# A mixture-of-experts kernel on one core: a wait for the second transfer back ahead of every indirect DMA, with new orders on all engines

## The chip, the core and the metric

The kernel runs on one core of a Trainium2 chip. A core has TensorE (PE), VectorE (DVE), ScalarE (ACT), GpSimd (POOL) and SyncE (SP); each runs its own list of instructions in order, and they meet at semaphores only. The metric is the device time of one execution in microseconds; it was 296.16 us before the change (median of three runs, 295.56 to 298.76).

## What is computed

Two layers over x of 16 x 256 rows of 128 numbers, in float32. In the reference (cut; the helpers are named as there):

```python
xn = _layernorm(x)
s = attn0(xn)     # f = xn W + b; softmax(f f^T + distance bias) f, in each of 16 batches
g = silu(ffn0(xn))  # shared SwiGLU + the best 2 of 8 experts for each row (SwiGLU, 256 wide)
x = x + s * g
xn = _layernorm(x)
s = attn1(xn)     # 16 heads, weights from column norms of xn Wqkv
g = silu(ffn1(xn))  # one of 8 experts for each batch, chosen by the batch's last row
x = x + s * g
```

The part that matters here is the routing of ffn0: each of 4096 rows goes to two of eight experts, so 8192 rows have to be sorted by expert, computed, and brought back to their places.

## The kernel before

Rows lie in 32 tiles of 128 (two tiles to a batch, four tiles to a "chunk" c = 0 to 7). Layer 0 turns the tiles (turn_in), makes features and router logits (features), the shared feed-forward part (gate, up, down) and the attention (turn_f, scores, turn_p, mix). DVE picks two experts for each row and computes where the row goes in a scratch in memory that is ordered by expert, in two groups: tiles 0 to 11 first (PE: ranks(0), DVE: best, second, positions, semaphore "places"), tiles 12 to 31 later.

**Dispatch.** GpSimd writes the rows to the scratch xs with indirect DMAs, disp(t): two for each tile, one for each of the row's experts, 64 in all (line 2386). They follow each other on GpSimd's list with nothing between. All of a group add to one semaphore, d_disp[0] or d_disp[1].

**Units.** The sorted rows are worked off in 71 units of 128 rows, four to a group. SP fetches a unit (fetch(u), line 280) into one of 16 places of XS: units 0 to 16 after the first group's dispatches (24 transfers), unit FULL = 17 and on after all 64. PE turns a group (turn_x, line 561), multiplies by the expert's weights (gate_up, line 575; down_e, line 583); ACT writes the result to one of eight YS buffers (down_e on ACT, line 1954).

**Scatter.** GpSimd sends each YS buffer back to the row's place in the scratch yc, scat(u), one indirect DMA a unit (line 2402, semaphore d_y[u % 8]). All 71 stand behind the 64 dispatches on GpSimd's list. ACT waits for scatter u - 8 before it writes YS again; SP waits for scatter u - 16 before it fetches into XS again.

**Collect.** SP brings the results back by chunks (collect(c), line 290), in three sets: chunks 0 to 2 when scatters up to unit 30 have landed, 3 to 6 at unit 62, 7 at unit 70. DVE adds them (add_results, line 1355), and layer 1 of those chunks follows (turn1, proj, heads, choose, ff_up, ff_out, spread, out1 on PE).

**Other work that the change moves.** copy_w1 (line 310) copies the second layer's first weights, 1 MB, from one place in memory to another; store_b (line 323) writes a small bias table that PE's fuse_b and DVE's fuse_b make from the weights WD; load_w2 (line 314) loads 1 MB into the space of XA and so waits for all dispatches; ends (line 333) writes zeros behind each expert's rows.

What sets the order: every engine's list is written out by hand as a sequence of such calls, with the semaphores in the helpers; the PSUM bank and the wait for its release stand in the call, as in scores(1, 4, s_hh, 1). No scheduler moves anything.

Of the kernel before, what the change touches and what calls it, by code (L numbers as in the profile page):

```python
# [22 lines left out]
NOWHERE = 1 << 20  # L23
EPS = 1e-5
# [31 lines left out]
class Tally:  # L56
# [5 lines left out]
    def up(self):  # L62
        self.n += 1
        return 1
# [6 lines left out]
def program(nc, D, out):  # L71
    with ExitStack() as ctx:
# [90 lines left out]
        d_disp = [sem(f"d_disp{g}") for g in range(2)]  # L163
# [76 lines left out]
        def _(e):  # L240
# [95 lines left out]

            copy_w1()
# [14 lines left out]
            store_b()  # L352
# [9 lines left out]
            fetch(21)  # L362
            fetch(22)
            store_w2(0)
# [5 lines left out]
            store_w2(1)  # L370
# [5 lines left out]
            store_w2(2)  # L376
# [19 lines left out]
            fetch(50)  # L396
            fetch(51)
            collect(2)
# [3 lines left out]
            fetch(55)  # L402
            fetch(56)
# [10 lines left out]
            store_w2(3)  # L414
# [20 lines left out]
            expert1(11)  # L435
            expert1(12)
            expert1(13)
            expert1(14)
            expert1(15)
            store(0)  # L440
            store(1)
# [9 lines left out]
        def _(e):  # L451
# [241 lines left out]
            gate(1, 4)  # L693
            turn_in(1, 5)
            up(0, 6)
            up(1, 7)
            features(2, 0)
            turn_in(2, 1, s_f, 1)
            features(3, 2, s_f, 2)
            turn_f(0, 3, s_sg, 1)  # L700
            gate(2, 5)
            features(4, 4, s_sg, 2)
            features(5, 6, s_hh, 1)
            turn_in(3, 0, s_f, 3)
            up(2, 7, s_hh, 2)
            down(0, 2, s_f, 4)
            features(6, 1)
            features(7, 3, s_ft, 1)
            scores(0, 4, s_f, 5)
            gate(3, 6, s_f, 6)  # L710
            up(3, 5, s_sg, 3)
            turn_f(1, 0)
            gate(4, 7, s_hh, 3)
            up(4, 2, s_sh, 1)
            ranks(0, 6, s_sg, 4)
            gate(5, 0, s_ft, 2)
            up(5, 7, s_sg, 5)
            down(1, 5)
            gate(6, 2, s_hh, 5)
            up(6, 0, s_sg, 6)  # L720
            down(2, 6, s_places, 1)
            turn_in(4, 1, s_f, 7)
            gate(7, 3, s_f, 8)
            turn_in(5, 5, s_sh, 2)
            features(8, 7)
            features(9, 2, s_sg, 7)
            up(7, 0, s_hh, 7)
            features(10, 6, s_sh, 3)
            gate(8, 1)
            up(8, 3, s_sg, 8)  # L730
            features(11, 5)
            down(3, 7, s_f, 9)
            turn_in(6, 0)
            turn_in(7, 2, s_f, 10)
            gate(9, 6, s_f, 11)
            features(12, 1, s_sg, 9)
            features(13, 5, s_f, 12)
            up(9, 3, s_hh, 9)
            features(14, 7, s_sh, 4)
            features(15, 0)  # L740
            down(4, 2)
            gate(10, 6, s_sg, 10)
            up(10, 1, s_f, 13)
            gate(11, 5, s_f, 14)
            up(11, 3)
            gate(12, 7, s_f, 15)
            gate(13, 0, s_f, 16)
            gate(14, 2, s_sh, 5)
            ranks(1, 6, s_sg, 11)
            up(12, 5, s_sg, 12)  # L750
            up(13, 7, s_sg, 13)
            down(5, 1)
# [1823 lines left out]
```

## Time and profile before

| what | value |
|---|---|
| median of three runs | 296.16 us (295.56, 296.16, 298.76) |
| the profiled execution, its own time | 294.96 us |
| its span in the profile | 292.8 us |
| mean granted TensorE clock in the span | 0.987 of full speed |
| indirect DMAs on GpSimd | 64 dispatches, 71 scatters |

The busy time of an engine is a mean over all stages. What bounds a stage is read from the engine's rows in order of time, from what its idle time waited for, and from the chain of waits that ended last. Times in the trace count from the span's start; the profiled execution takes 2.16 us more than its span.

### The profile page before, as it was taken

To read this page: it belongs to the slowest core of one execution; us is meant where nothing else is said; L and a number is where in the kernel's file an instruction comes from. 1 tells how busy PE (TensorE), PEld (TensorE's weight loads), DVE (VectorE), ACT (ScalarE), POOL (GpSimd) and SP (SyncE) were. 2 spreads that over 40 slices of the span, in tenths; PEclk is the share of its full clock that TensorE was granted. 3 is DMA by queue.
4 is the path that set the end of the run, shared out by engine and by line. 5 is a ranking of instruction groups with operands and counts; after the bars stand their busy time and mean duration, and the time that the engine had idled before them with its cause. 6 is when DMAs were issued, how large, how long until landed. Compare 5 with 4: busy or idle time off the path is not lost.

```text
span 292.8 us, 7084 instructions
## 1 busy us (share of the span) xinstructions
PE 279.7 (96%) x2038; PEld 246.8 (84%) x2038; DVE 218.9 (75%) x831; ACT 211.6 (72%) x491; POOL 145.5 (50%) x167
## 2 busy tenths in 40 slices
PE   8999999999999999599999999999999996999994
PEld 6685776588999999599999999999898775888883
DVE  4998988998968655234445899865599958789885
ACT  2895675339669853255656697986999999899981
POOL 3100777777777777777567647557233222031100
PEclk9999999999999999799999999999999999899999
DMA  6996111146411114535434743421383124240334
GB/s 205 315 379 225 36 57 48 56 121 140 117 57 55 49 57 129 176 106 151 130 96 99 232 148 83 129 73 51 138 277 82 36 74 108 72 113 0 107 101 153
DMA packets 29013, 35.00 MB, mean 120 GB/s; under 512 B 4632, under 2 KB 22178, under 8 KB 28720
## 3 DMA queue, kind: packets, MB, share of 16 engines
q1 hardware_dynamic: 24656, 26.09, 30.5%
q0 software_dynamic: 4320, 8.47, 8.5%
q8 instruction: 17, 0.28, 0.4%
q14 instruction: 20, 0.16, 0.2%
HBM read 21.93 MB, written 14.12 MB: 123 GB/s over the span
## 4 chain that ended last, share of the span: by engine, by line
PE 80%; ACT 5%; issue 4%; DMA 4%; DVE 3%; POOL 2%; POOLq 0%; ACTq 0%; DVEq 0%
PE PS L575 17%; PE PS L583 8%; PE PS L667 6%; PE PS L518 5%; PE PS L504 5%; PE PS L510 5%; PE PS L654 4%; PE PS L526 4%; PE PS L546 4%; PE PS L633 3%; PE PS L478 3%; DMA yc_scratch<-YS,XS 3%; PE PS L561 2%; PE PS L645 2%; POOL yc_scratch L2402 2%
## 5 line engine op out<-in xcount | busy, mean ns | idle before, releaser
L2402 POOL DMA_INDIRECT yc_scratch<-YS,XS x71 | 71.7, 1010 | 51.2 <-ACT YS L1954 36.8
L575 PE MATMUL PS<-XG,XT 128*128 128x128 f32 x568 | 71.9, 280 | 0.0
L575 PEld LDWEIGHTS PS<-XG,XT 128*128 128x128 f32 x568 | 68.2, 196 | 0.1
L1315 DVE COPY XT<-WE 128x512 f32 x71 | 31.2, 446 | 38.3 <-PE PS L575 35.7
L2386 POOL DMA_INDIRECT xs_scratch<-XA,POS x32 | 32.7, 1020 | 26.2 <-issue 25.9
L1947 ACT ACTIVATE EP<-PS 128x256 f32<-128x256 f32 x71 | 26.6, 387 | 25.2 <-PE PS L575 25.1
L583 PE MATMUL PS<-WE,HHE 128*128 x284 | 40.6, 278 | 3.6 <-DVE HHE L1303 3.5
L583 PEld LDWEIGHTS PS<-WE,HHE 128*128 128x128 f32 x284 | 36.2, 192 | 4.9 <-issue 4.5
L2386 POOL DMA_INDIRECT xs_scratch<-XB,POS x32 | 31.2, 976 | 9.8 <-issue 9.1
L1303 DVE TENSOR_TENSOR HHE<-EP,PS 128x256 f32<-128x256 f32 x71 | 28.6, 413 | 5.8 <-ACT EP L1947 4.9
L1954 ACT ACTIVATE YS<-PS,XS 128x128 f32<-128x128 f32 x71 | 25.9, 374 | 8.5 <-DMA yc_scratch<-YS,XS 4.8
L2395 POOL COPY XT<-C 128x256 f32<-128x256 f32 x16 | 6.4, 430 | 34.2 <-DVE C L1428 32.1
L1082 DVE TENSOR_SCALAR XA<-X,MV,RS 128x128 f32<-128x128 f32 x64 | 18.1, 349 | 0.6
L1921 ACT ACTIVATE EP<-EP,NM 128x256 f32<-128x256 f32 x32 | 15.9, 502 | 2.5 <-PE PS L536 1.9
L518 PEld LDWEIGHTS PS<-WB,EP 128*128 128x128 f32 x128 | 15.3, 192 | 2.4 <-issue 2.2
L1071 DVE BATCH_NORM_STATS2 ST<-X 128x6 f32<-128x128 f32 x64 | 13.8, 276 | 3.6 <-DMA X<-in_x 3.6
L546 PE MATMUL PS<-F,EP 128*128 128x128 f32 x128 | 16.2, 275 | 0.0
L504 PE MATMUL PS<-XT,WB 128*128 128x512 f32 x32 | 15.9, 595 | 0.0
L526 PE MATMUL PS<-FT 128*128 128x256 f32 x64 | 15.9, 381 | 0.0
L510 PE MATMUL PS<-XT,WB 128*128 128x512 f32 x32 | 15.9, 594 | 0.0
L546 PEld LDWEIGHTS PS<-F,EP 128*128 128x128 f32 x128 | 15.6, 192 | 0.2
L518 PE MATMUL PS<-WB,EP 128*128 128x128 f32 x128 | 15.7, 276 | 0.0
(219 smaller groups left out, 587.1 us busy)
## 6 DMA issues: line engine op xcount, KB each, us to landing
XS<-xs_scratch SPq DMA_DIRECT2D x71, 65.0 KB
XB<-yc_scratch SPq DMA_DIRECT2D x8, 512.0 KB, 4.4
WE<-in_we SPq DMA_DIRECT2D x1, 3072.0 KB, 15.3
X<-in_x SPq DMA_DIRECT2D x8, 256.0 KB, 5.6
out<-X SPq DMA_DIRECT2D x8, 256.0 KB, 2.2
S<-wf_scratch SPq DMA_DIRECT2D x7, 257.0 KB
XB<-wf_scratch SPq DMA_DIRECT2D x6, 257.0 KB
yc_scratch<-YS,XS POOLq DMA_INDIRECT x71, 2.7
```

Of the source, the lines that this page charges most:

```text
L504: e.matmul(PS[k][:, :], WB[:, f * 128:(f + 1) * 128], tile(XT, 4 * c, 4), start=True, stop=True).then_inc(p_g, 1)
L510: e.matmul(PS[k][:, :], WB[:, 256 + f * 128:256 + (f + 1) * 128], tile(XT, 4 * c, 4), start=True, stop=True).then_inc(p_u, 1)
L518: m = e.matmul(PS[k][:, t * 128:(t + 1) * 128], HHS[:, (2 * c + f) % 3, t * 128:(t + 1) * 128], WB[:, 512 + f * 128:512 + (f + 1) * 128], ...
L526: m = e.matmul(PS[k][:, i * 256:(i + 1) * 256], tile(FT, 2 * b + i), tile(FT, 2 * b, 2), start=True, stop=True)
L546: m = e.matmul(PS[k][:, i * 128:(i + 1) * 128], PT[:, kb, j, i * 128:(i + 1) * 128], F[:, 2 * b + j, 0:128], start=j == 0, stop=j == 1)
L575: m = e.matmul(PS[k][:, f * 128:(f + 1) * 128], WC[:, u % 4, f * 128:(f + 1) * 128], XG[:, g % 2, j * 128:(j + 1) * 128], start=True, stop ...
L583: m = e.matmul(PS[k][:, 0:128], HHE[:, u % 3, f * 128:(f + 1) * 128], WE[:, bass.ds(reg[u // 4][u % 4] + (512 + f * 128), 128)], start=f = ...
L1303: e.tensor_tensor(HHE[:, u % 3, :], SGE[:, u % 3, :], PS[k][:, 256:512], ALU.mult).then_inc(s_hhe, 1)
L1315: e.tensor_copy(WC[:, u % 4, :], WE[:, bass.ds(reg[u // 4][u % 4], 512)]).then_inc(s_wc, 1)
L1947: e.activation(SGE[:, u % 3, :], PS[k][:, 0:256], ACT.Silu, bias=0.0, scale=1.0).then_inc(s_sge, 1)
L2386: e.indirect_dma_start(out=xs, out_offset=bass.IndirectOffsetOnAxis(ap=POS[:, s, t:t + 1], axis=0), in_=T[:, t, :], in_offset=None, bounds ...
L2402: e.indirect_dma_start(out=yc, out_offset=bass.IndirectOffsetOnAxis(ap=XS[:, g % 4, j, 128:129].bitcast(U32), axis=0), in_=YS[:, u % 8, :] ...
```

## The change

Each of GpSimd's indirect DMAs now waits until the second one ahead of it has landed (DEPTH = 2). For that the dispatches count on two semaphores in turn instead of one for each group, and who waits for a group's dispatches (fetch(0), fetch(17), load_w2) waits for both. The lists of calls on all engines are new. Cut to its core, with one or two lines for each list:

```diff
+DEPTH = 2
-        d_disp = [sem(f"d_disp{g}") for g in range(2)]
+        d_disp = [sem(f"d_disp{i}") for i in range(DEPTH)]
...
+            def dispatched(tiles):
+                for i in range(DEPTH):
+                    e.wait_ge(d_disp[i], 16 * ((2 * tiles - i + DEPTH - 1) // DEPTH))
...
                 if u == 0:
                     e.wait_ge(s_experts, 1)
-                    e.wait_ge(d_disp[0], 16 * 2 * NTS[0])
+                    dispatched(4 * CA)
                 if u == FULL:
                     e.wait_ge(d_fill, 16 * (NE + 1))
-                    e.wait_ge(d_disp[1], 16 * 2 * NTS[1])
+                    dispatched(NT)
...
             def load_w2():
-                e.wait_ge(d_disp[1], 16 * 2 * NTS[1])
+                dispatched(NT)
...
+            store_b()
             copy_w1()
             ends()
...
-            store_b()
...
-                for s, T in ((0, XA), (1, XB)):
-                    e.indirect_dma_start(out=xs, out_offset=bass.IndirectOffsetOnAxis(ap=POS[:, s, t:t + 1], axis=0),
+                for n, T in ((2 * t, XA), (2 * t + 1, XB)):
+                    if n >= DEPTH:
+                        e.wait_ge(d_disp[n % DEPTH], 16 * (n // DEPTH))
+                    e.indirect_dma_start(out=xs, out_offset=bass.IndirectOffsetOnAxis(ap=POS[:, n % 2, t:t + 1], axis=0),
...
-                                         oob_is_err=False).then_inc(d_disp[g], 16)
+                                         oob_is_err=False).then_inc(d_disp[n % DEPTH], 16)
...
                 e.wait_ge(s_ys, u + 1)
+                if u >= DEPTH:
+                    p = u - DEPTH
+                    e.wait_ge(d_y[p % 8], 16 * (p // 8 + 1))
...
-            scores(1, 3, s_sg, 16)
+            scores(1, 4, s_hh, 1)
...
-            turn_x(0, 1, s_s, 2)
+            turn_x(0, 5, s_sg, 15)
```

On GpSimd, at the start of the dispatches; before (a name in brackets is the semaphore that the row waits for, under the program's name for it):

```order
L2372 COPY XB<-XA 128x4x128 [waits xa,rows3]
L2372 COPY XB<-XA 128x4x128 [waits xa] x2
L2386 DMA xs_scratch<-XA,POS 34688x130 [waits xb_copied,places,columns]
L2386 DMA xs_scratch<-XB,POS 34688x130
L2386 DMA xs_scratch<-XA,POS 34688x130
```

and now, at the same place:

```order
L2377 COPY XB<-XA 128x4x128 [waits xa,rows3]
L2377 COPY XB<-XA 128x4x128 [waits xa] x2
L2392 DMA xs_scratch<-XA,POS 34688x130 [waits xb_copied,places,columns]
L2392 DMA xs_scratch<-XB,POS 34688x130
L2392 DMA xs_scratch<-XA,POS 34688x130 [waits d_disp0]
L2392 DMA xs_scratch<-XB,POS 34688x130 [waits d_disp1]
```

From the third dispatch on each waits for a landing, and the 71 scatters likewise from the third (d_y0 to d_y7); the dispatches keep their place ahead of all scatters.

On SP, behind the first loads; before (WD are the second layer's weights, CI holds the experts' ends):

```order
L262 DMA WE<-in_we 128x6144
L263 DMA WD<-in_wd 128x809
L310 DMA wf_scratch<-in_w 1024x258
L333 TENSOR_LOAD CI [waits ends]
L335 ISA
```

and now:

```order
L263 DMA WE<-in_we 128x6144
L264 DMA WD<-in_wd 128x809
L328 DMA bf_scratch<-BS 8x384 [waits fused_bias]
L315 DMA wf_scratch<-in_w 1024x258
L338 TENSOR_LOAD CI [waits ends]
```

store_b with its wait now stands ahead of copy_w1, which had followed the loads at once.

On PE, ahead of ranks(0), the two matmuls that read BFC alone; before (L504 is gate, L510 up, L518 down, L526 scores, L495 turn_f, L478 features):

```order
L478 MATMUL PS3<-WA,XT 128x136 [waits ft,xt]
L478 MATMUL PS3<-WA,XT 128x136
L526 MATMUL PS4<-FT 128x256 [waits f,ft]
L526 MATMUL PS4<-FT 128x256
L504 MATMUL PS6<-XT,WB 128x512 [waits f,xt]
L510 MATMUL PS5<-XT,WB 128x512 [waits silu_gate]
L495 MATMUL PS0<-C,F 128x128 [waits f]
L495 MATMUL PS0<-C,F 128x128 x3
L504 MATMUL PS7<-XT,WB 128x512 [waits h_shared,xt]
L510 MATMUL PS2<-XT,WB 128x512 [waits shared_out]
L488 MATMUL PS6<-BFC 128x96 [waits silu_gate,upper,mask]
```

and now (the same functions stand five lines further down):

```order
L509 MATMUL PS0<-XT,WB 128x512 [waits xt]
L515 MATMUL PS1<-XT,WB 128x512 [waits f]
L500 MATMUL PS2<-C,F 128x128 [waits f]
L500 MATMUL PS2<-C,F 128x128 x3
L509 MATMUL PS5<-XT,WB 128x512 [waits f,xt]
L500 MATMUL PS6<-C,F 128x128 [waits f]
L500 MATMUL PS6<-C,F 128x128 x3
L509 MATMUL PS0<-XT,WB 128x512 [waits silu_gate,xt]
L509 MATMUL PS5<-XT,WB 128x512 [waits silu_gate,xt]
L493 MATMUL PS2<-BFC 128x96 [waits ft,upper,mask]
L494 MATMUL PS2<-BFC 128x96
```

In the list, turn_in(3), features(6), features(7), up(3), up(4) and down(0) stood ahead of ranks(0) and now stand behind it; scores(1), turn_f(2) and gate(5) stand ahead of it now. Further on, turn_x(0) and gate_up(0) to gate_up(2) stand ahead of most of scores and mix, and mix(13) to mix(15) ahead of gate_up(8).

## Rows read from the trace of the kernel before

**Rows 1.** The page, part 1: busy us, share of the span, instructions.
```profile
PE 279.7 (96%) x2038; PEld 246.8 (84%) x2038; DVE 218.9 (75%) x831; ACT 211.6 (72%) x491; POOL 145.5 (50%) x167
```

**Rows 2.** Windows: stretch, length, busy us of each engine, granted clock, DMA share, GB/s.
```profile
113.80:126.00 12.20, 8.67 (x63) 8.49 (x62) 3.45 (x9) 3.58 (x12) 9.22 (x9) 0.86 0.55 173
126.00:160.00 34.00, 34.00 (x303) 33.82 (x302) 15.18 (x41) 20.78 (x52) 23.68 (x25) 1.00 0.46 120
160.00:190.00 30.00, 29.89 (x266) 29.55 (x265) 26.47 (x85) 23.88 (x56) 18.70 (x19) 1.00 0.49 147
190.00:208.00 18.00, 17.86 (x155) 16.94 (x155) 10.55 (x32) 14.84 (x35) 11.37 (x12) 1.00 0.19 57
235.00:292.80 57.80, 51.19 (x347) 44.10 (x345) 45.76 (x190) 47.87 (x105) 6.81 (x17) 0.96 0.31 92
```

**Rows 3.** Timeline of POOL: start, us, what, [idle before, released by].
```profile
29.43 1.14 POOL L2386 DMA_INDIRECT xs_scratch<-XA,POS  x1 [16.76 <-issue]
30.87 1.04 POOL L2386 DMA_INDIRECT xs_scratch<-XB,POS  x1 [0.30 <-issue]
...
111.54 0.97 POOL L2386 DMA_INDIRECT xs_scratch<-XB,POS  x1 [0.30 <-issue]
112.81 0.97 POOL L2402 DMA_INDIRECT yc_scratch<-YS,XS  x1 [0.30 <-ACT YS L1954]
...
204.51 0.97 POOL L2402 DMA_INDIRECT yc_scratch<-YS,XS  x1 [0.30 <-issue]
```

**Rows 4.** Line 2386, the dispatches: from an instruction's start to its landing.
```profile
DMA to landing us min/median/max: 2.3/2.4/3.4
```

**Rows 5.** Line 2402, the scatters: all, then from 126, 160 and 190 us.
```profile
DMA to landing us min/median/max: 2.1/2.7/4.3
...
DMA to landing us min/median/max: 2.2/2.9/4.2
...
DMA to landing us min/median/max: 2.2/3.0/4.0
...
DMA to landing us min/median/max: 2.1/2.2/4.0
```

**Rows 6.** Timeline at 225 us: ACT's result and the scatter that it releases.
```profile
225.72 0.42 ACT L1954 ACTIVATE YS<-PS,XS 128x128 f32<-128x128 f32 x1
...
226.91 1.05 POOL L2402 DMA_INDIRECT yc_scratch<-YS,XS  x1 [3.43 <-ACT YS L1954]
```

**Rows 7.** Chain that ended last, 113 to 122 us: start, us, what.
```profile
114.09 5.22 DMA yc_scratch<-YS,XS
119.31 0.02 issue
119.33 0.02 ACTq L1953
```

**Rows 8.** The same chain, 204 to 216 us.
```profile
205.78 2.27 DMA yc_scratch<-YS,XS
208.05 4.04 DMA XB<-yc_scratch
...
212.12 0.69 DVE F L1355
```

**Rows 9.** DMA issues: count, size, median us from issue to landing.
```profile
wf_scratch<-in_w SPq DMA_DIRECT2D x1, 1032.0 KB, 18.2
...
WD<-in_wd SPq DMA_DIRECT2D x1, 404.5 KB, 15.5
```

**Rows 10.** Timeline of SP: start, us, what it issues.
```profile
10.61 0.44 SPq L263 DMA_DIRECT2D WD<-in_wd  x1
11.10 0.65 SPq L310 DMA_DIRECT2D wf_scratch<-in_w  x1
...
65.96 8.10 SPq L280 DMA_DIRECT2D XS<-xs_scratch  x13
...
113.84 0.34 SPq L314 DMA_DIRECT2D XA<-in_w  x1
```

**Rows 11.** Timeline: ranks and positions, the turn of units 16 to 19, gate_up.
```profile
25.19 0.21 PE L488 MATMUL PS<-BFC 128*128 128x96 bf16 x1
...
26.00 0.34 DVE L1184 TENSOR_TENSOR_SCAN XS<-ONE,PS 128x96 f32<-128x96 f32 x1
...
125.48 0.60 PE L561 MATMUL PS<-C,XS 128*128 128x128 f32 x4
...
127.26 0.94 PE L575 MATMUL PS<-XG,XT 128*128 128x128 f32 x7
...
205.66 2.94 PE L575 MATMUL PS<-XG,XT 128*128 128x128 f32 x24
```

More of the change, by code:

```diff
@@ L692, in _ @@
             gate(0, 3)
-            gate(1, 4)
+            up(0, 4)
             turn_in(1, 5)
[L695 to L724, printed above, removed]
@@ L741, in _ @@
-            down(4, 2)
[L742 to L752, printed above, removed]
-            gate(15, 3)
-            up(14, 0, s_sg, 14)
-            up(15, 2, s_sg, 15)
-            down(6, 6, s_places, 2)
@@ L836, in _ @@
-            down_e(11, 6, s_ys, 8)
-            gate_up(13, 0)
-            down_e(12, 5, s_s, 13)
-            gate_up(14, 7)
-            gate_up(15, 4, s_ys, 9)
-            down_e(13, 1, s_ys, 10)
-            down_e(14, 2, s_ys, 11)
-            turn_x(4, 3)
-            down_e(15, 6, s_ys, 12)
-            fuse(0, 0)
-            gate_up(16, 5, s_ys, 13)
-            gate_up(17, 7)
+            turn_f(0, 6)
+            gate(1, 7)
+            turn_in(2, 0)
+            features(2, 1)
+            features(3, 2)
@@ new lines, in _ @@
+            scores(0, 3, s_sg, 1)
+            features(4, 5)
+            features(5, 6)
+            scores(1, 4, s_hh, 1)
+            up(1, 7, s_sg, 2)
+            gate(2, 0)
+            up(2, 1, s_f, 3)
+            turn_f(1, 2)
+            gate(3, 5, s_f, 5)
+            turn_f(2, 6)
+            gate(4, 0, s_sg, 3)
+            gate(5, 5, s_sg, 4)
+            ranks(0, 2, s_ft, 2)
+            up(3, 6, s_ft, 3)
+            down(0, 7)
+            fuse_b(0, s_sg, 5)
+            turn_in(3, 2, s_places, 1)
@@ new lines, in _ @@
+            up(4, 7, s_sh, 1)
+            down(1, 1)
+            features(6, 6)
+            features(7, 5, s_sg, 6)
+            up(5, 0, s_fb, 1)
+            turn_in(4, 2)
+            gate(6, 7, s_hh, 5)
+            features(8, 1, s_sh, 2)
+            features(9, 6, s_f, 7)
+            down(2, 5, s_f, 8)
+            turn_in(5, 0)
+            gate(7, 2)
+            turn_in(6, 7, s_sg, 7)
+            features(10, 1, s_f, 9)
+            features(11, 6, s_f, 10)
+            turn_in(7, 5, s_sh, 3)
@@ new lines, in _ @@
+            features(12, 0)
+            features(13, 2, s_sg, 8)
+            turn_f(3, 7)
+            features(14, 1, s_f, 11)
+            features(15, 6, s_f, 12)
+            turn_f(4, 5)
+            turn_f(5, 0, s_f, 13)
+            up(6, 2, s_f, 14)
+            up(7, 7, s_ft, 4)
+            turn_f(6, 1, s_f, 15)
+            gate(8, 6, s_f, 16)
+            up(8, 5, s_ft, 5)
+            down(3, 2)
+            turn_f(7, 0, s_ft, 6)
+            gate(9, 7)
+            gate(10, 1, s_ft, 7)
@@ new lines, in _ @@
+            turn_x(0, 5, s_sg, 15)
+            up(15, 2, s_sh, 6)
+            down(7, 6)
+            scores(2, 1)
+            scores(3, 7, s_sg, 16)
+            gate_up(0, 0, s_sh, 7)
+            turn_x(1, 5)
+            gate_up(1, 2)
+            gate_up(2, 3, s_nm, 1)
+            scores(4, 6, s_sh, 8)
+            turn_x(2, 4, s_nm, 2)
+            turn_p(0, 5, s_xg, 2)
+            turn_p(1, 1, s_nm, 3)
+            scores(5, 7, s_nm, 4)
+            mix(0, 5)
+            turn_p(2, 1, s_pt, 2)
@@ new lines, in _ @@
+            gate(4, 7)
+            gate(5, 2)
+            gate(6, 3)
+            gate(7, 5)
+            turn_x(3, 6)
+            down_e(2, 1)
+            down_e(3, 4)
+            mix(15, 0)
+            down_e(4, 7)
+            down_e(5, 6)
+            gate(8, 2)
+            down_e(6, 1)
+            down_e(7, 3)
+            gate(9, 4)
+            gate(10, 5)
+            gate(11, 6)
+            down_e(8, 0)
+            gate(12, 1)
+            gate(13, 2)
+            down_e(9, 7)
```

1573 lines of the change are left out of this document (771 added, 802 removed).

## The prediction

> **What bounds the kernel now.** I read the busy row of the page first. TensorE is busy for 279.7 of 292.8 us and GpSimd for only 145.5 [rows 1], so the averages say that TensorE bounds the program. Then I read the stretches. TensorE is busy without a gap from 126 to 208 us, and the one real hole before the tail lies between 113.8 and 126: 8.67 of 12.2 us busy, at a mean granted clock of 0.86 [rows 2]. The tail after 235 us holds 51.19 of 57.8 us. So TensorE itself leaves little slack; what matters is whether anything else becomes slower than it.
>
> The candidate is GpSimd's own row in order of time. Its 64 dispatches (two per tile) start at 29.43 us and the last starts at 111.54; the first scatter follows at 112.81 [rows 3]. That is 82.11 us for 63 steps, 1.30 us a step: 0.97 us of work plus a gap of 0.30 us, and nothing waits for a landing. GpSimd is therefore a solid block for over 80 us, and units from number 17 on (FULL) cannot be fetched before its end: SP sends load_w2, which waits for the last dispatch, at 113.84 [rows 10]. The scatters queue behind it: the ring of eight YS buffers runs full, ACT waits for a scatter's landing until 119.3, and TensorE starves with it [rows 7]. So GpSimd is off the average but on the path at one place already, with no slack there. Scatter 62, the last that collect(3) needs, starts at 204.51. The chain goes from the scatters' landing to collect(3) at 208.05 and to DVE's first addition of set 1 at 212.12 [rows 8]; the program ends 80.7 us later (292.8 - 212.1).
>
> **The wait, step by step.** A transfer may now start only when the second one back has landed. A dispatch lands 2.3/2.4/3.4 us (least, median, most) after its start [rows 4], a scatter 2.1/2.7/4.3 us; by stretch the scatters' medians are 2.9 and 3.0 us from 126 to 190 and 2.2 us after that [rows 5]. To this comes the time from a semaphore to the start on GpSimd. No row of before shows a wait for a landing there, but one shows the same engine released by ACT while it stood idle: ACT ends at 225.72 + 0.42 = 226.14 and the scatter starts at 226.91, 0.77 us later [rows 6]. I take 0.77, because the wait stands in the same place in the instruction stream. The lower bound is a release that costs nothing: a sequencer that went on at the landing, as ACT's does after 0.02 us [rows 7].
>
> Two transfers thus need landing + 0.77 us, where now they need 2 x 1.27 = 2.55 us from the 0.97 and 0.30 of a step. With 2.4 us for a dispatch this is 3.17 us, over the limit by 0.62. The wait binds on nearly every transfer.
>
> The Trainium skill, "DMA: Bandwidth & Descriptors", section "Anatomy of one DMA", speaks for a smaller price: about 2.0 us fixed plus bytes / 436e3 for a transfer from GpSimd, and about 50 ns for the sequencer's dispatch. For 66.5 KB that is an estimate of 2.15 + 0.05 = 2.2 us for two, under 2.55, and by it the wait would cost nothing. The rows are 2.4 and 0.77, so the sum goes by them.
>
> **The dispatches.** The orders in front of them are new. Ahead of ranks(0) TensorE no longer runs turn_in(3), two features, up(3), up(4) and down(0), and runs scores(1), turn_f(2) and gate(5) instead. DVE has one up between the mask and positions(0) where it had two. In before ranks(0) ran at 25.19 and positions(0) began only at 26.00 [rows 11]. DVE's stats0(4), which ACT's root0(4) waits for, now lies ahead of prob(0), so the mask itself comes hardly sooner. I take 1.2 us of gain for the first dispatch, so 28.2 us; bounds 0 and 2.4 us. The last dispatch then starts near 28.2 + 31 x 3.17 + 1.3 = 127.8 and the first scatter at 28.2 + 32 x 3.17 = 129.6.
>
> SP now has store_b first, which waits for fuse_b and so for WD (landed 15.5 us after its issue at 10.61 [rows 9, 10]); copy_w1 stands behind it. Its 1 MB copy took 18.2 us from 11.10, before the dispatches [rows 9, 10]. Now it lies beside the first ones. The nearest row is the scatter beside the 1 MB load of W2, which landed after 5.22 us [rows 7], 2.8 us over 2.4. If one or two transfers are hit this costs 3 to 6 us; bounds 0 and 8. I take 3: first scatter at 132.6 instead of 112.8.
>
> **What waits behind.** Queued on GpSimd behind each waiting dispatch are all later ones and all 71 scatters. Units 0 to 15 need only the first 24 dispatches, which land near 28.2 + 11 x 3.17 + 1.3 + 2.4 + 3 = 70 us, where SP's first fetch now goes out at 65.96 [rows 10]. TensorE has turn_x(0) earlier in its order now, before scores(2), and will stand there some microseconds. That hole costs nothing of its own, because the next one is longer: everything that does not need units 16 and up fits before 121 us now, and YS has eight buffers, so ACT stops at down_e(8) until scatter 0 has landed, at about 135. The moved mix and scores work fills holes on TensorE but cannot shorten GpSimd's block. The extra mix(13) to mix(15) and fuse fill only some 4 us.
>
> **The scatters.** From then on GpSimd sets the pace, not TensorE: now the products of units 16 to 63 take TensorE from 127.26, behind their first turn, to 205.66, where unit 64 begins [rows 11]: 78.4 us for 48 units, 1.63 us each. For the scatters' landing I take 2.6 us, between the 2.2 of the quiet stretch and the 2.9 of the busy one, because fetches and scatters will come a little more thinly; bounds 2.1 and 3.0. Two scatters need 2.6 + 0.77 = 3.37 us, 1.69 each, over 1.63. Scatter 62 starts at 132.6 + 31 x 3.37 = 237.1. From its start to DVE's first addition it took 212.12 - 204.51 = 7.6 us, so set 1 starts at 244.7 instead of 212.1: 32.6 us late. TensorE cannot fill that, since its order puts work of set 0 only between units 50 and 70.
>
> The tail of 80.7 us stays, less what is ahead of it now (mix(14), mix(15), heads(1), some spread): I take 2.5 us off; bounds 0 and 5. Later landings (scatters 63 to 70, collect(7)) follow DVE's order after that addition as before.
>
> **Sum.** -1.2 + 32 x 3.17 - 83.4 (the dispatches' present 112.81 - 29.43) + 3 = +19.8 us at the first scatter; 31 x 3.37 - 91.7 (the present 204.51 - 112.81) = +12.8 us at scatter 62; -2.5 us in the tail: +30 us. Against the profiled execution's own time, 294.96 us (span 292.8 and 2.2 around it), this makes 325.0 us. That execution lay 1.2 us below the median of the runs, 296.16; I leave this within the rounding.
>
> **Rivals.**
> *TensorE carries the middle.* If scatters land in 2.2 us throughout, because only two are in flight, a pair needs 2.97 us, 1.49 each, faster than TensorE's 1.63; the scatters catch up and only the hole counts. First scatter at 129.6 without the copy's price; the group of units 16 to 19, whose turn ran at 125.48, needs scatter 3 landed and fetched again, at about 129.6 + 4.3 + 2.2 + 3.5 = 139.6: 14 us late, less some 3 us of filling: 306 us. For it: the landings after 190 us. Against it: 2.9 and 3.0 us in the middle.
> *The wait costs nothing* (the other side). If a landing releases GpSimd within 0.15 us, a pair is at most 2.55 us and the wait never binds. Then the gain of 1.2 us at the first dispatch stays, and the hole of 3.5 us at 113.8 to 126 may close in part: 292 us. It decides from landing + release = 2.55 us. This is also what the skill's figures give, as worked out above. Against it: 0.77 us.
> *Landings are slower still.* With 2.5 us for dispatches, 8 us for the copy and 3.0 us for scatters: first scatter 28.2 + 32 x 3.27 + 8 = 140.8, scatter 62 at 140.8 + 31 x 3.77 = 257.7, 53 us late: 346 us. For it: the two chains of landings are tied by the 1.27 us between neighbours, so one late landing can delay both.
>
> **Chances.** Forecast (311 to 342) 0.70, TensorE carries the middle 0.12, slower still 0.10, the wait costs nothing 0.08. The range of 8 in 10 reaches from 305 to 342 us. A measurement of this kernel tells about 1% from no change. The last case is split: faster by over 1% 0.05, within 1% 0.04 (with some luck of the first kind); slower 0.91.
>
> **What would show it.** In the changed kernel GpSimd's dispatch rows should show idle time before each, released by the DMA, of about 0.6 us, and a step of 1.55 to 1.65 us; starts should lie 0.77 us behind the landing of the second one back. The first scatter should lie near 130 us, scatter 62 near 237, DVE's first addition of set 1 near 245, and TensorE idle over 35 us, most of it between 63 and 141. A release of under 0.2 us, or a step still at 1.3 us, would make the prediction wrong at its root; a first scatter near 130 with an end near 306 would say that the scatter pace was mis-sized.

## The result and the profile after

The changed kernel takes 341.91 us (median of ten runs, 338.55 to 346.00), the kernel before 296.83 us (ten runs, 294.34 to 298.76). The ratio is 1.1495, with a 95% interval of 1.1444 to 1.1546: 15% slower, some 44 us. Some executions of a kernel run slower than its others; the ratios, here and below, are taken without them, the medians with them. The forecast was 325.0 us with a range of 305 to 342, so the direction was right, the size fell short by 17 us, and the measured time lies 0.1 us inside the range. The profiled execution of the changed kernel took 343.40 us, its span 341.2 us, against a forecast span of 322.8. That execution lies 1.5 us above the median, and 18.4 us of span have to be explained.

The page of the changed kernel, part 1 (busy us, share, instructions), answers to [rows 1]:

```profile
PE 295.4 (87%) x2038; PEld 255.8 (75%) x2038; DVE 220.7 (65%) x831; ACT 212.9 (62%) x491; POOL 146.0 (43%) x167
```

No engine has more instructions than before and GpSimd is busy for 0.5 us more, but the span has grown by 48.4 us: most of that time went into waiting. TensorE's busy time grew by 15.7 us with the same 2038 matmuls. Its windows (stretch; length; busy us of PE, PEld, DVE, ACT, POOL; granted clock; DMA share; GB/s) answer to [rows 2]:

```profile
72.00:138.00 66.00, 59.55 (x428) 54.32 (x427) 36.52 (x140) 38.23 (x124) 39.01 (x41) 0.95 0.21 58
148.00:193.00 45.00, 38.48 (x303) 37.44 (x304) 16.43 (x43) 21.47 (x55) 26.29 (x28) 0.92 0.35 97
193.00:215.00 22.00, 16.06 (x138) 15.36 (x137) 12.96 (x36) 10.00 (x27) 9.86 (x10) 1.00 0.44 128
256.00:265.00 9.00, 1.38 (x6) 1.38 (x7) 4.39 (x12) 2.04 (x6) 3.00 (x4) 0.70 0.77 264
```

Where TensorE ran nearly without a gap before (126 to 208 us), it now idles 6.5 us between 148 and 193 and 5.9 between 193 and 215, and then 7.6 us between 256 and 265, ahead of the tail. The mean granted clock is 0.95, 0.92 and 0.70 in three of these stretches.

The wait itself, in a quiet piece of GpSimd's timeline of the changed kernel (start, us, what, [idle before, released by]); L2392 is now the line of the dispatches:

```profile
88.41 0.97 POOL L2392 DMA_INDIRECT xs_scratch<-XB,POS  x1 [0.87 <-DMA xs_scratch<-XB,POS]
89.69 0.97 POOL L2392 DMA_INDIRECT xs_scratch<-XA,POS  x1 [0.31 <-issue]
91.47 0.97 POOL L2392 DMA_INDIRECT xs_scratch<-XB,POS  x1 [0.81 <-DMA xs_scratch<-XB,POS]
```

One step takes 1.28 us as before and the next 1.78, so a pair takes 3.06 us where [rows 3] showed 2.55. The chain that ended last shows what such a pair consists of (start, us, what):

```profile
120.45 2.28 DMA xs_scratch<-XB,POS
...
122.75 0.03 POOLq L2392
122.78 0.73 issue
123.52 0.85 POOL xs_scratch L2392
```

The dispatch lands 2.28 us after its start, and 0.79 us pass (122.73 to 123.52) before the engine begins the transfer that waited for it. That is the release that the prediction took as 0.77 us from the scatter in [rows 6] that ScalarE sets free.

But not all pairs are quiet. The first dispatches, and the scatters (line L2411) from 138 us and from 193 us on:

```profile
36.61 1.04 POOL L2392 DMA_INDIRECT xs_scratch<-XB,POS  x1 [1.34 <-DMA xs_scratch<-XB,POS]
40.95 1.12 POOL L2392 DMA_INDIRECT xs_scratch<-XA,POS  x1 [3.31 <-DMA xs_scratch<-XB,POS]
...
138.00 0.97 POOL L2411 DMA_INDIRECT yc_scratch<-YS,XS  x1 [0.30 <-issue]
...
141.06 0.97 POOL L2411 DMA_INDIRECT yc_scratch<-YS,XS  x1 [0.81 <-ACT YS L1959]
145.40 0.97 POOL L2411 DMA_INDIRECT yc_scratch<-YS,XS  x1 [3.37 <-ACT YS L1959]
...
196.01 0.97 POOL L2411 DMA_INDIRECT yc_scratch<-YS,XS  x1 [1.14 <-ACT YS L1959]
200.27 1.44 POOL L2411 DMA_INDIRECT yc_scratch<-YS,XS  x1 [3.28 <-DMA yc_scratch<-YS,XS]
202.01 0.97 POOL L2411 DMA_INDIRECT yc_scratch<-YS,XS  x1 [0.30 <-issue]
205.71 0.97 POOL L2411 DMA_INDIRECT yc_scratch<-YS,XS  x1 [2.73 <-DMA yc_scratch<-YS,XS]
206.99 0.97 POOL L2411 DMA_INDIRECT yc_scratch<-YS,XS  x1 [0.30 <-issue]
210.76 0.97 POOL L2411 DMA_INDIRECT yc_scratch<-YS,XS  x1 [2.80 <-DMA yc_scratch<-YS,XS]
```

Five steps (from one start to the next) take 4.34, 4.34, 4.26, 3.70 and 3.77 us. (The row at 145.40 names ACT as its releaser, but the result that it sends had been there for over ten microseconds. It is scatter 3 and waits for scatter 1, which by the chain below lands at 139.27 + 5.30 = 144.57; ScalarE was released by the same landing.) SyncE's timeline (start, us, what it issues) has a large transfer just ahead of each: the copy of W1, the load of W2, and three collects of 512 KB:

```profile
32.78 0.65 SPq L315 DMA_DIRECT2D wf_scratch<-in_w  x1
...
139.06 0.34 SPq L319 DMA_DIRECT2D XA<-in_w  x1
...
193.76 0.38 SPq L295 DMA_DIRECT2D XB<-yc_scratch  x1
...
200.37 0.43 SPq L295 DMA_DIRECT2D XB<-yc_scratch  x1
...
205.47 0.43 SPq L295 DMA_DIRECT2D XB<-yc_scratch  x1
```

In the chain that ended last (start, us, what) the scatters beside these land after 5.30, 5.54, 4.62 and 4.23 us, where the median landing of all 71 is 2.3. The last two rows of this excerpt answer to [rows 8]:

```profile
139.27 5.30 DMA yc_scratch<-YS,XS
...
193.91 5.54 DMA yc_scratch<-YS,XS
...
200.27 4.62 DMA yc_scratch<-YS,XS
...
205.71 4.23 DMA yc_scratch<-YS,XS
...
253.98 2.20 DMA yc_scratch<-YS,XS
...
260.50 0.69 DVE F L1360
```

Scatter 62 starts at 253.98 us (204.51 before), DVE's first addition of set 1 runs at 260.50 (212.12 before), and the program ends 80.7 us after it, as before.

Not all of the way from 138 to 254 us goes from landing to landing. The same chain also has stretches in which it runs through the fetch of a unit, TensorE's products and ScalarE's result, among them this one:

```profile
214.53 1.82 DMA XS<-xs_scratch
...
223.73 1.79 PE PS L580 x16
```

These stretches (147.7 to 157.2, 159.8 to 166.7, 175.6 to 183.2 and 214.3 to 229.7 us) are some 39 of the 116 us.

### The profile page after: what moved, and what is told of

The parts are those of the page before. It is cut to its first block, busy times and chain, and to the rows that moved or that the text cites. A ratio compares the mean times of both kernels' runs of the same rounds, so it can differ in the third digit from the quotient of the medians.

```text
span 341.2 us, 7149 instructions
## 1 busy us (share of the span) xinstructions
PE 295.4 (87%) x2038; PEld 255.8 (75%) x2038; DVE 220.7 (65%) x831; ACT 212.9 (62%) x491; POOL 146.0 (43%) x167
## 4 chain that ended last, share of the span: by engine, by line
DMA 36%; PE 31%; issue 16%; POOL 7%; DVE 4%; ACT 4%; POOLq 1%; SPq 0%; ACTq 0%; DVEq 0%
DMA xs_scratch<-XB,POS 14%; DMA yc_scratch<-YS,XS 13%; DMA xs_scratch<-XA,POS 6%; PE PS L580 5%; PE PS L672 5%; PE PS L659 5%; POOL xs_scratch L2392 4%; POOL yc_scratch L2411 4%; PE PS L588 3%; PE PS L638 2%; DMA XS<-xs_scratch 2%; PE PS L460 2%; PE PS L650 2%; PE PS L615 2%; PE PS L609 1%
## 5 line engine op out<-in xcount | busy, mean ns | idle before, releaser
L2411 POOL DMA_INDIRECT yc_scratch<-YS,XS x71 | 73.7, 1038 | 65.4 <-ACT YS L1959 33.0
L580 PE MATMUL PS<-XG,XT 128*128 128x128 f32 x568 | 74.3, 282 | 2.7 <-ACT XG L1943 2.7
L580 PEld LDWEIGHTS PS<-XG,XT 128*128 128x128 f32 x568 | 70.1, 198 | 4.0 <-ACT XG L1943 3.7
L588 PE MATMUL PS<-WE,HHE 128*128 x284 | 42.4, 285 | 11.1 <-DVE HHE L1308 11.1
L2392 POOL DMA_INDIRECT xs_scratch<-XA,POS x32 | 31.7, 990 | 32.5 <-DVE POS L1209 14.3
L2392 POOL DMA_INDIRECT xs_scratch<-XB,POS x32 | 31.1, 972 | 28.7 <-DMA xs_scratch<-XB,POS 18.1
L566 PE MATMUL PS<-C,XS 128*128 128x128 f32 x71 | 11.6, 288 | 15.0 <-DMA XS<-xs_scratch 14.9
L523 PEld LDWEIGHTS PS<-WB,EP 128*128 128x128 f32 x128 | 18.3, 224 | 5.8 <-DVE EP L1123 4.0
L566 PEld LDWEIGHTS PS<-C,XS 128*128 128x128 f32 x71 | 8.2, 145 | 16.6 <-DMA XS<-xs_scratch 16.5
L1123 DVE TENSOR_TENSOR EP<-EP,PS 128x512 f32<-128x512 f32 x16 | 10.8, 682 | 14.4 <-PE PS L515 9.0
L523 PE MATMUL PS<-WB,EP 128*128 128x128 f32 x128 | 19.0, 312 | 0.8 <-DVE EP L1123 0.8
L1943 ACT ACTIVATE XG<-PS 128x512 f32<-128x512 f32 (+1 forms) x18 | 10.7, 593 | 13.3 <-PE PS L566 12.5
L1087 DVE TENSOR_SCALAR XA<-X,MV,RS 128x128 f32<-128x128 f32 x64 | 18.3, 360 | 0.6
```

The source lines that it names most:

```text
L523: m = e.matmul(PS[k][:, t * 128:(t + 1) * 128], HHS[:, (2 * c + f) % 3, t * 128:(t + 1) * 128], WB[:, 512 + f * 128:512 + (f + 1) * 128], ...
L566: m = e.transpose(PS[k][:, j * 128:(j + 1) * 128], XS[:, g % 4, j, 0:128], ident)
L580: m = e.matmul(PS[k][:, f * 128:(f + 1) * 128], WC[:, u % 4, f * 128:(f + 1) * 128], XG[:, g % 2, j * 128:(j + 1) * 128], start=True, stop ...
L588: m = e.matmul(PS[k][:, 0:128], HHE[:, u % 3, f * 128:(f + 1) * 128], WE[:, bass.ds(reg[u // 4][u % 4] + (512 + f * 128), 128)], start=f = ...
L1087: m = e.tensor_scalar(XA[:, t, 0:128], X[:, t, :], MV[:, t, 0:1], RS[:, t:t + 1], ALU.subtract, ALU.mult)
L2392: e.indirect_dma_start(out=xs, out_offset=bass.IndirectOffsetOnAxis(ap=POS[:, n % 2, t:t + 1], axis=0), in_=T[:, t, :], in_offset=None, bo ...
```

## The experiments

Each ratio is to the kernel before, measured on the same chip; what a kernel costs in us below is its ratio's excess over 1 times 296.5 us. The theory was that the price of a transfer is landing plus some 0.8 us, two at a time, and that the new orders matter little; the rivals stand with each run. Times that are read from GpSimd's rows come from the profiled execution of each kernel.

**The new orders without the wait.** The changed kernel without its two waits:

```diff
                 for n, T in ((2 * t, XA), (2 * t + 1, XB)):
-                    if n >= DEPTH:
-                        e.wait_ge(d_disp[n % DEPTH], 16 * (n // DEPTH))
...
-                if u >= DEPTH:
-                    p = u - DEPTH
-                    e.wait_ge(d_y[p % 8], 16 * (p // 8 + 1))
```

The dispatches count by group again, as in the kernel before, on one semaphore each.

> The changed kernel's orders with both waits taken out (the dispatches count on one semaphore for each group again). Theory: the wait is the whole cost, by landing plus release; without it the dispatches step at 1.27 to 1.30 us again, the first scatter starts near 111.5 us, and the time is 290 to 298 us. Rival (the new orders cost a part, through the weights' copy beside the dispatches, the earlier first units and the later mix): 305 us or more, with the first scatter still near 112.

Measured: 305.68 us, ratio 1.0315 (1.0250 to 1.0379). The theory fell, the rival's time came: the orders alone cost 9 us. But the first scatter, which both had near 112, starts at 118.98, and GpSimd's timeline of this kernel shows why:

```profile
118.98 0.97 POOL L2406 DMA_INDIRECT yc_scratch<-YS,XS  x1 [8.76 <-ACT YS L1959]
```

The dispatches run at 1.29 us a step on the mean and the last starts at 109.24, 2 us earlier than before, but then GpSimd stands 8.76 us for the first result: down_e(0), which ran at 99.87 us in the kernel before, runs at 117.08 here, since scores, turn_p and mix of the attention stand ahead of it. These lists of calls suit a GpSimd that comes out of its dispatches at 138; for one that comes out at 110 they bring the first result late.

**The wait with the old orders.** The kernel before with the two waits, DEPTH = 2 and the two semaphores, all lists of calls as in the kernel before.

> The orders of before with both waits put in. Theory: the same steps as in the changed kernel, 1.7 us a dispatch and 1.85 us a scatter, so the first scatter near 138 to 140, scatter 62 near 255, and 340 to 350 us. Rival (the new orders cost a part): under 325 us. Second rival (the new orders are what makes the wait bearable): over 355 us.

Measured: 352.29 us, ratio 1.1779 (1.1691 to 1.1867). Its times alone are used here. By the ratio it takes 349 us, inside the theory's 340 to 350. The wait alone costs 53 us; the wait and the new orders together cost 44 us. So the orders, which cost 9 us without the wait, win 8 us with it: (1.1779 - 1.1495) x 296.5 = 8.4, give or take 3 by the two intervals.

**The wait ahead of the dispatches alone, and ahead of the scatters alone**, with the new orders. The first leaves out the wait of the scatters (the last three lines of the diff above), the second that of the dispatches (its first two).

> The changed kernel with the wait at the dispatches alone; the scatters run free. Theory: the first scatter at about 138 us as in the changed kernel, then scatters at 1.3 us until they catch up with TensorE; the turn of units 16 to 19 some 20 us later than before, all of which stays: 314 to 321 us. Rival (the scatters alone set the end, the dispatches' delay is taken in by units that wait anyway): under 305 us.

> The changed kernel with the wait at the scatters alone; the dispatches run free. Theory: first scatter at about 111.5 us, then 1.85 us each, scatter 62 near 226 instead of 204.5, and 314 to 321 us; this and the run with the wait at the dispatches alone add up to the whole. Rival (TensorE carries the middle, at 1.63 us a unit, and a scatter's late landing is hidden by eight buffers): under 305 us.

Measured: 315.82 us, ratio 1.0657 (1.0570 to 1.0743), and 321.39 us, 1.0845 (1.0765 to 1.0924). The first lies in the theory's range and the second 0.4 us over it, but that the two add up to the whole fell. Over the orders alone (1.0315) the first wait costs 10 us and the second 16, but both together cost 35. The first scatter and scatter 62 in GpSimd's timeline of the kernel whose dispatches wait:

```profile
138.75 1.03 POOL L2408 DMA_INDIRECT yc_scratch<-YS,XS  x1 [0.30 <-issue]
...
229.08 0.97 POOL L2408 DMA_INDIRECT yc_scratch<-YS,XS  x1 [0.30 <-issue]
```

The same two in the timeline of the kernel whose scatters wait:

```profile
119.37 0.97 POOL L2409 DMA_INDIRECT yc_scratch<-YS,XS  x1 [8.77 <-ACT YS L1959]
...
231.56 0.97 POOL L2409 DMA_INDIRECT yc_scratch<-YS,XS  x1 [0.71 <-issue]
```

Free scatters need 90.3 us for 62 steps, 1.46 each, and catch up some of a late start: 19.8 us late at the first against the orders alone (118.98), 13.6 late at the 63rd, which starts at 215.46 there. Bound scatters need 112.2 us from an early start and 116.0 in the changed kernel (138.00 to 253.98): they catch nothing up. So at scatter 62 both waits together cost 38.5 us where the two alone cost 13.6 and 16.1: bound scatters don't win back what the dispatches lost.

**One in flight.** The changed kernel with DEPTH = 1, in a single execution:

```diff
-DEPTH = 2
+DEPTH = 1
```

> The changed kernel with a wait for the transfer just ahead (DEPTH = 1). Theory: each dispatch then costs landing plus release, 2.3 + 0.82 = 3.1 us, up to 3.3 with late landings: first scatter near 28 + 64 x 3.2 = 233 us, scatter 62 near 233 + 62 x 3.4 = 444 us, end about 87 us later, near 530 us. Rival (part of the release is hidden behind the instruction before, steps of 2.5 us): about 440 us.

Measured: 534.78 us, with a span of 532.6. The theory's step of landing plus release is to be seen bare in GpSimd's timeline, without the neighbour's 1.27 us in between:

```profile
101.06 0.97 POOL L2392 DMA_INDIRECT xs_scratch<-XA,POS  x1 [2.10 <-DMA xs_scratch<-XB,POS]
104.14 0.97 POOL L2392 DMA_INDIRECT xs_scratch<-XB,POS  x1 [2.11 <-DMA xs_scratch<-XA,POS]
```

This step is 3.08 us; the mean is 3.19 over the dispatches and 3.33 over the scatters, late landings included. Scatter 62 was expected at 444 us and started at 438.0, and the rival's 440 us for the whole is out. The price of a waited transfer is settled with this.

**Three in flight.** The kernel before, old orders, with the wait for the third one back: as the second experiment, with DEPTH = 3.

> The orders of before, with a wait for the third transfer back instead of the second (DEPTH = 3). Theory: the price is landing plus a release of 0.82 us, against the time that the transfers between take anyway; for three that is 3.8 us, and 2.3 + 0.82 = 3.1 us is well under it, so only landings above 3.0 us bind: 296 to 301 us, first scatter within 2 us of 112.8. Rival (what costs is that GpSimd's sequencer waits at all and can't run ahead, whatever it waits for): 310 us or more, with steps of 1.5 us or more.

Measured: 302.32 us, ratio 1.0220 (1.0156 to 1.0284). The rival of 310 and more is out, but the theory of a free wait missed by a little as well. GpSimd's timeline at its longest gap among the dispatches and at the first scatter:

```profile
68.03 0.97 POOL L2392 DMA_INDIRECT xs_scratch<-XB,POS  x1 [1.89 <-DMA xs_scratch<-XB,POS]
...
116.30 0.97 POOL L2411 DMA_INDIRECT yc_scratch<-YS,XS  x1 [0.30 <-issue]
```

Three steps of 1.27 us make 3.82, and 2.28 + 0.79 fits into that with 0.75 us to spare, so a quiet triple costs nothing (the gap stays 0.30). Yet the first scatter is 3.5 us late and the span 5.4 us longer. What is left to cost something are landings of over 3.82 - 0.79 = 3.0 us, and the chain that ended last has such a one just ahead of that gap of 1.89 us:

```profile
62.62 4.62 DMA xs_scratch<-XA,POS
```

The second longest gap of the dispatches, 1.04 us at 41.06, comes behind one of 3.84 us. These two gaps are 2.3 of the 3.5 us.

**The copy of W1 ahead of the store again.** The changed kernel with copy_w1 right behind the loads again, as it stood before, and store_b behind it:

```diff
+            copy_w1()
             store_b()
-            copy_w1()
             ends()
```

> The changed kernel with the 1 MB copy of weights ahead of the bias store on SP again, so that it runs before the dispatches. Theory: two of the first dispatches landed late beside it (steps of 4.35 and 2.3 us) and each late landing delays all that follow: 3 to 4 us come back, first scatter near 134.5 us, 337 to 340 us. Rival (the copy only shifts what the group's landing would have waited for anyway): 341 to 343 us.

Measured: 340.85 us, ratio 1.1509 (1.1420 to 1.1598), against 1.1495 for the changed kernel: by the times no difference is shown. In the one profiled execution the slow steps at 34 to 41 us are gone, the first scatter starts 4.5 us sooner (133.54; 1.1 of these because the first dispatch starts at 26.93 instead of 27.99), scatter 62 5.6 us sooner (248.42) and the span is 4.3 us shorter. The forecast had put 3 us on this copy; the profile agrees with its size (the dispatches take 3.4 us less), the times neither show it nor exclude it.

**TensorE kept at work in its longest wait.** Sixty matmuls of no use ahead of down_e(67), where TensorE stands idle for 7.69 us in the changed kernel; what they write is overwritten.

```diff
+                if u == 67:
+                    when(free, n)
+                    free = None
+                    for _ in range(60):
+                        e.matmul(PS[k][:, 0:256], BFC[:, 1, 0:128], BFC[:, 1, :], start=True, stop=True)
```

> The changed kernel with 60 further matmuls (128x256, bf16, results unused) on TensorE ahead of down_e of unit 67, where it stands idle for 7.7 us while DVE waits for the collected chunk 3. Theory: the granted clock is then not halved from 259.6 to 273.2 us, and the tail from DVE's first addition of set 1 is 77 to 79 us instead of 80.7: 337 to 340 us. Rival (in that stretch the chain goes by DVE and ACT, and TensorE's clock is hidden): 341 to 343 us.

Measured: 344.15 us, ratio 1.1658 (1.1574 to 1.1742): by the times nothing is won; they are even some 5 us above those of the changed kernel, give or take 3, for a reason that was not found. The stretch behind the wait, first of the changed kernel and then of this one (columns as above):

```profile
266.00:271.00 5.00, 5.00 (x20) 4.59 (x20) 3.29 (x11) 4.19 (x7) 2.53 (x3) 0.50 0.71 188
...
266.00:271.00 5.00, 5.00 (x22) 4.64 (x21) 4.04 (x10) 4.92 (x8) 3.61 (x2) 0.50 0.80 224
```

The added matmuls hold the granted clock at 1.00 until 265 us, but from 266 to 271 it is at half in both kernels: the edit made the stretch at half clock shorter (some 7 us instead of 14) and did not remove it. DVE's first addition of set 1 also comes later than the 260.50 of the changed kernel, in DVE's timeline of this one:

```profile
261.80 0.69 DVE L1365 TENSOR_TENSOR F<-XB 128x512 f32<-128x512 f32 x1 [9.55 <-DMA XB<-yc_scratch]
```

Both spans end at 341.2 us, so the tail from that addition is 79.4 us here and 80.7 in the changed kernel. That is the theory's direction, short of its 77 to 79 us, in one execution of each. Whether TensorE's lower clock costs something in the tail is left open by this run.

**Small loads beside the scatters.** The changed kernel with an eighth of W2 loaded and an eighth of the first three collects; the rest of these inputs is left out, so the second layer computes with other numbers there. Waits, orders and counts stay.

```diff
-                e.dma_start(YC[...], yc.rearrange(...)[c]).then_inc(d_yt[c], 16)
+                m = 64 if c < 3 else 512
+                e.dma_start(YC[...][:, :, 0:m], yc.rearrange(...)[c][:, :, 0:m]).then_inc(d_yt[c], 16)
...
-                e.dma_start(W2, D["w2"]).then_inc(d_w2, 16)
+                e.dma_start(W2[:, 0:128], D["w2"][:, 0:128]).then_inc(d_w2, 16)
```

> The changed kernel with the load of W2 cut to an eighth of its columns (128 KB of 1 MB) and the collects of the first three chunks cut to an eighth of theirs; what they leave out is not loaded, so the second stage works on stale rows there and the output is another. Every wait, every order and every count of transfers stays. What it tells apart is why four steps of the scatters took 3.7 to 4.3 us in the changed kernel (141.06 to 145.40 beside the load of W2, 196.01 to 200.27, 202.01 to 205.71 and 206.99 to 210.76 beside the collects) where the others took 1.27 or 1.8. Theory: a transfer that shares the DMA engines with a large load lands late, and with two in flight its lateness is paid in full. Then all four steps come to 2.5 us or less, the 63rd scatter starts near 245 to 247 (253.98 in the changed kernel), and the time is 332 to 335 us. Rival: they are late for another reason, the small fetches or the writes of the scatters themselves; then the steps stay, the 63rd scatter starts at 252 or later, and the time is 340 to 343 us.

Measured: 334.49 us, ratio 1.1284 (1.1199 to 1.1369), the theory's number; scatter 62 starts at 245.24. GpSimd's timeline of this kernel, at the places of the slow steps:

```profile
139.68 0.96 POOL L2412 DMA_INDIRECT yc_scratch<-YS,XS  x1 [0.82 <-ACT YS L1960]
141.05 0.96 POOL L2412 DMA_INDIRECT yc_scratch<-YS,XS  x1 [0.41 <-ACT YS L1960]
...
188.87 1.01 POOL L2412 DMA_INDIRECT yc_scratch<-YS,XS  x1 [0.52 <-issue]
191.95 0.97 POOL L2412 DMA_INDIRECT yc_scratch<-YS,XS  x1 [2.08 <-DMA yc_scratch<-YS,XS]
193.24 0.97 POOL L2412 DMA_INDIRECT yc_scratch<-YS,XS  x1 [0.31 <-issue]
195.57 1.13 POOL L2412 DMA_INDIRECT yc_scratch<-YS,XS  x1 [1.36 <-DMA yc_scratch<-YS,XS]
```

SyncE's timeline has the first collect here:

```profile
191.97 0.38 SPq L296 DMA_DIRECT2D XB<-yc_scratch  x1
```

The step beside the load of W2 is gone (1.37 us instead of 4.34), and the same three steps beside the collects take 2.33, 2.34 and 1.90 us instead of 4.26, 3.70 and 3.77. So all four are under the 2.5 us that the theory named, 8.1 us less in all. The step of 3.08 us at 188.87 is over before the first collect is issued, so it has another cause, which was not looked for; steps of up to 3.4 us stand at other places too. From the first to the 63rd scatter it takes 108.6 us instead of 116.0.

**The hole of the kernel before.** If a scatter beside a large load lands late, then the hole of the kernel before at 117 us, beside its load of W2 [rows 2, 7, 10], should move with the load. Two kernels without the wait, with the old orders: the first issues the load four fetches later,

```diff
             fetch(15)
-            load_w2()
             fetch(16)
...
             fetch(19)
+            load_w2()
             fetch(20)
```

and the second also has fuse(0), which reads it, later on TensorE and ScalarE:

```diff
             down_e(15, 6, s_ys, 12)
-            fuse(0, 0)
             gate_up(16, 5, s_ys, 13)
...
             down_e(17, 3)
+            fuse(0, 0)
             gate_up(19, 2, s_ys, 15)
```

> The kernel before, without the wait and with its own orders, with one edit: SyncE issues the load of W2 four fetches later, behind the 20th instead of the 16th. In the kernel before TensorE has a hole between 113.8 and 126 us, at the same time as that load of 1 MB. Theory: the scatters of the first units land late beside the load, the first fetched tile is late by that, and the hole goes with the load: the first turn of the second half starts about 3 us earlier (125.48 before), and the time is 291 to 294 us. Rival: the hole comes from the time at which the dispatches end and the first output tile is ready, whatever is loaded beside it; then the turn stays within 1 us of 125.5, and the time is 295 to 297 us.

> The kernel before, without the wait, with the load of W2 behind the 20th fetch and also fuse(0), the first matmuls that read it, three gate_up and two down_e later on TensorE (ahead of gate_up(19)) and at the same place on ScalarE. With the load alone moved, the first turn of the second half came at 120.8 instead of 125.5, but TensorE then stood 3.05 us for the load's landing at 124.9. Theory: with fuse(0) at about 125.6 neither hole is left, and the 3 us show in the time: 292 to 294 us, 1% under before. Rival: TensorE catches up by its own and the end is set by the scatters and collects, which do not come sooner (scatter 62 started at 204.31 there and 204.51 in before); then the time stays at 296 to 298 us.

Measured: 297.33 us, ratio 1.0043 (0.9999 to 1.0087), and 302.93 us, ratio 1.0139 (1.0090 to 1.0189). Neither beats the kernel before: the first takes about the time of its rival, the second is slower than either of its forecasts. In the first the turn of units 16 to 19 starts at 120.82 us instead of 125.48, 4.7 us earlier where its theory said 3. TensorE's timeline of the first has a wait of 0.58 us at 117, where the kernel before had 3.53, and a new one for the load itself:

```profile
117.47 0.71 PE L583 MATMUL PS<-WE,HHE 128*128 x4 [0.58 <-DVE HHE L1303]
...
125.07 1.13 PE L678 MATMUL PS<-WD,XA 128*128 128x128 f32 x8 [3.05 <-DMA XA<-in_w]
```

ScalarE's timeline of the second, where fuse(0) no longer waits there:

```profile
125.83 0.37 ACT L1954 ACTIVATE YS<-PS,XS 128x128 f32<-128x128 f32 x1 [4.25 <-DMA yc_scratch<-YS,XS]
```

The hole did go with the load: ScalarE now waits 4.25 us at 125.8 (4.13 at 124.8 in the first of the two) for a scatter beside the moved load, where it had waited until 119.3 before [rows 7]. The chain of the second has a scatter beside the moved load that lands after 5.85 us. So the mechanism holds here too, and the gain was still not there: with the ring of YS full, the scatter that the load met at its new place was waited for. In the second kernel TensorE waits 3.85 us at 126.73 and 2.02 at 137.94, and from 126 to 150 us it is busy for 21.25 us at a mean clock of 0.86, against 24.00 at 1.00 in the kernel before. Its scatter 62 starts at 210.25 us, some 6 us late.

## Why the prediction was right, and where its size failed

The measured 341.91 us lie at the very edge of the range, and the rival of slower landings, given 0.10, came nearer than the forecast: it had 346 us, the first scatter at 140.8 (138.00 measured) and scatter 62 at 257.7 (253.98), where the forecast had 325.0, 132.6 and 237.1. That the range held is in part luck.

**Right: the wait binds, and its price.** GpSimd was read as the candidate behind an average that spoke for TensorE. No pair of dispatches or of scatters up to scatter 62 starts less than 3.03 us apart, where it was 2.55 before, so none kept its old pace. The wait is not alone in setting the scatters' pace, though: for a third of their 116 us the chain runs through fetches and products of units, as shown above. The release was forecast at 0.77 us and is 0.79; the quiet landing was taken at 2.4 us and is 2.28. So a quiet pair is 3.06 us, a little under the 3.17 of the sum. The idle time of 0.6 us that was to stand before each dispatch is the mean of 0.3 and 0.8 in turn: in a quiet pair one of the two has to wait. The rival that the wait costs nothing needed landing plus release under 2.55 us and is out. The Trainium skill, "DMA: Bandwidth & Descriptors", section "Anatomy of one DMA", was near for the landing: its figures gave an estimate of 2.15 us, where these rows show 2.28. It has no figure for the release; the dispatch of about 50 ns, which the prediction put in that place, is far below the 0.79 us of these rows. It was the release that decided the sign. The rival that TensorE carries the middle, at 306 us, is out too: the scatters' pair would have had to be under 2 x 1.63 us, and its mean is (253.98 - 138.00) / 31 = 3.74.

**Wrong: the dispatches' landing, too small by 5.6 us.** The terms "32 x 3.17" and 3 us for the copy gave 104.4 us from the first dispatch to the first scatter; it took 138.00 - 27.99 = 110.0. Quiet pairs alone would make 32 x 3.06 = 98 us, so lateness adds 12 us, where the forecast had 6.5 in it (3 for the copy and 3.5 by the larger landing). The copy's part was right: its two steps of 2.31 and 4.34 us are 3.6 over two quiet ones. The rest is spread over single late landings at other places (3.96 us at 66.20 and 3.38 at 97.62 are the longest of these in the chain), which a median of 2.4 does not hold. The first dispatch itself came at 27.99, forecast 28.2.

**Wrong: the scatters' landing, too small by 11.5 us, the largest miss.** "31 x 3.37" gave 104.5 us; it took 116.0. Quiet pairs make 31 x 3.06 = 95 us and lateness 21. Four steps beside the load of W2 and the collects hold 16.07 - 4 x 1.53 = 9.95 of these. The step that failed is the choice of 2.6 us "between the 2.2 of the quiet stretch and the 2.9 of the busy one". The median of the landings did fall, to 2.3 us, as was argued; but the pace is not set by the median. With two in flight the next transfer but one waits for each late one, all others stand behind it on the same engine's list, and the bound scatters gave nothing back (112.2 us from an early start, 116.0 from a late one). The prediction had this sentence ("one late landing can delay both") under the rival of slower landings, at 0.10, and had priced the four meetings with large transfers in no term of the scatters, though it had priced the one of the dispatches. Taking those four transfers to an eighth took 8.1 us off the four steps, 7.4 off the 116.0 and some 6, give or take 3, off the time; that is shown. No run tried what makes the other half of the lateness. By the chain, which is inferred from semaphore events, 6 to 7 of its 11 us lie in the four stretches that run through fetches and products of units, so there "GpSimd sets the pace, not TensorE" was too simple; the rest stays open.

The bound of 3.0 us from the busy stretch [rows 5] would have given 31 x 3.77 = 116.9, next to the measured 116.0. It would have been right by its size, not by its reading, since no typical scatter took 3.0.

**Right by a little less: from scatter 62 to the addition** it took 6.5 us, forecast 7.6.

**Wrong: the tail, by 2.5 us.** The forecast took 2.5 us off 80.7 for work that now lies ahead of it; the tail is 80.7 again. The kernel with the added matmuls had a tail of 79.4 us, with a shorter stretch at the lower clock, but the clock fell there too; so what kept the tail long stays open.

These terms make the miss: 5.4 at the first scatter (5.6, less 0.2 at the first dispatch), 11.5, -1.1 and 2.5 are 18.3 of the 18.4 us of span.

**Wrong: where TensorE would idle.** It was to be idle over 35 us, most of it between 63 and 141. It is idle for 45.8 us, but between 63 and 141 for 6.5 only: scores and mix, moved behind the first units, fill that stretch well, while 31 us of the idling lie behind 138. So the hole of the dispatches was covered, and the pace of the scatters was not.

**Half seen: the new orders.** The prediction gave them 1.2 us at the first dispatch, 2.5 in the tail and a cost of 3 for the copy, and nothing else. They are worth some 8 us beside the wait, give or take 3, and cost 9 without it. It asked what the wait does to these orders, not what these orders would do at the old pace.

## What to carry to other kernels

Compare landing plus release with the engine's own time for as many transfers as may be in flight: with two that was 3.06 against 2.55 us here, and the wait cost 53 us with the old orders; with three it was 3.06 against 3.82, quiet steps cost nothing, and the kernel was still 2% slower, with its longest gaps behind late landings. Price such a wait by every landing there is, each meeting with a large transfer by itself, and not by the median: what is bound has no slack in which a late one is given back. And an order of work is planned for a pace; measure a change that has both parts also with each alone, because here the orders had opposite signs with and without the wait.

## What the runs showed of the hardware

- From a landing to the start of the indirect DMA that waits for it, GpSimd took 0.79 us, of which 0.73 lie behind its sequencer's last record. Where the same engine waits for nothing, the gap between two of its transfers is 0.30 us.
- An indirect scatter of 128 rows, whose median landing was 2.3 us in the changed kernel, took 5.22 and 5.30 us beside a 1 MB load, and 4.23 to 5.54 us beside a collect of 512 KB; when the load was moved in time, it met another scatter, which landed after 5.85 us.
- TensorE's mean granted clock was 0.70 over 9 us (256 to 265) in which TensorE was busy for 1.38 us, and 0.50 from 266 to 271, when it was busy again without a gap. In the kernel with the added matmuls it was 1.00 until 265 us; TensorE then stood for 2.62 us, and from 266 to 271 the clock was 0.50 all the same.
